# First attention of a gated cross-attention block: output projection ahead of the second bank's scores, reciprocal ahead of normalising x

## The edit

In the first attention (layer 0) TensorE issues the output projection of tile s - 3 between the first and the second bank's scores of tile s + 1; it stood behind the second bank's. VectorE issues the reciprocal of the sums of tile s ahead of the normalisation of x of tile s + 3; it stood behind it. The waits move with their operations, and the second attention's order is as it was.

```diff
                         if ok(s + 1):
                             maximum(s + 1, odd, 2)
+                        if ok(s) and layer == 0:
+                            dve.wait_ge(sum_done, s + 1)
+                            wait(dve, nrm_done, s - 1)
+                            nc.vector.reciprocal(srec[:, par, :], ssum[:, par, :]).then_inc(rec_done, 1)
...
                                                     ALU.subtract, ALU.mult).then_inc(xn_done, 1)
                         if combine and ok(s + 5):
                             add_expert(s + 5, odd, pair + 2 + par, 1)
-                        if ok(s) and layer == 0:
-                            dve.wait_ge(sum_done, s + 1)
-                            wait(dve, nrm_done, s - 1)
-                            nc.vector.reciprocal(srec[:, par, :], ssum[:, par, :]).then_inc(rec_done, 1)
...
                             scores(s + 1, odd, 0, b1)
-                            scores(s + 1, odd, 1, b1)
                         if ok(s - 3) and layer == 0:
                             t = s - 3
                             pe.wait_ge(ot_done, t + 1)
                             for c in range(C):
                                 last = nc.tensor.matmul(pO, OT[:, odd, c, :], wo0[:, c, :], start=(c == 0), stop=(c == C - 1))
                             last.then_inc(out_done, 1)
+                        if ok(s + 1):
+                            scores(s + 1, odd, 1, b1)
```

## What the kernel has to compute

```python
x = x + jnp.tanh(g_xattn[0]) * _L0_xattn_ref(_layernorm(x, axis=-1), ctx_1024, ...)
...
def _L0_xattn_ref(q, c, W_kv, b_kv, W_o, b_o):   # 16 heads of 16 columns
    kv = c @ W_kv + b_kv
    ...
    logits = jnp.einsum('bhqd,bhkd->bhqk', qh, k) * scale
    attn = jax.nn.softmax(logits, axis=-1)
    values = jnp.einsum('bhqk,bhkd->bhqd', attn, v)
    values = values.transpose(0, 2, 1, 3).reshape(Bc, Sq, embed_dim)
    out = values @ W_o + b_o
```

## Where the time went without the edit

| quantity | value |
|---|---|
| time, median of 3 runs | 1224.05 us (1217.31 to 1229.98) |
| time of the profiled execution | 1213.31 us |
| its span | 1211.6 us |
| TensorE busy (matmul) | 1095.3 us, 90% |
| VectorE busy | 785.2 us, 65% |
| ScalarE busy | 666.7 us, 55% |
| GpSimd busy | 539.7 us, 45% |
| in the stretch 120 to 140 us: TensorE, VectorE, ScalarE, GpSimd busy | 17.19, 16.95, 17.25, 14.31 us of 20 |
| granted TensorE clock in that stretch | 1.00 |

### Its profile

How to read it: one execution, slowest core, us unless ns; L and a number is a source line. 1 busy time by engine, 2 the same in 40 slices (tenths; PEclk the granted TensorE clock), 3 DMA queues, 4 the chain that set the end, 5 groups by cost and what they waited for, 6 DMA issues and landing times. The chain is left out here.

```text
span 1211.6 us, 28665 instructions
## 1 busy us (share of the span) xinstructions
PE 1095.3 (90%) x8582; PEld 849.0 (70%) x8583; DVE 785.2 (65%) x1661; ACT 666.7 (55%) x2278; POOL 539.7 (45%) x631
## 2 busy tenths in 40 slices
PE   7688888858779999999999999997999999978898
PEld 3466666645468888888888888784677777755443
DVE  5788888767847554444554544364788888874653
ACT  4888888835335333333333332354888888764453
POOL 5577777666032222221222220326999999731100
PEclk9899999979789999999999999998999999999999
DMA  5440000035333442222222331302111111000112
GB/s 179 147 134 1 1 1 1 1 110 201 108 109 80 108 98 78 65 77 75 78 74 74 78 71 49 120 9 66 36 36 35 32 33 33 19 1 1 35 35 70
DMA packets 93527, 77.48 MB, mean 64 GB/s; under 512 B 49108, under 2 KB 84048, under 8 KB 93329
## 3 DMA queue, kind: packets, MB, share of 16 engines
q1 hardware_dynamic: 86641, 57.93, 16.7%
q0 software_dynamic: 6816, 18.62, 5.6%
HBM read 47.69 MB, written 18.61 MB: 55 GB/s over the span
## 5 line engine op out<-in xcount | busy, mean ns | idle before, releaser
L1450 ACT ACTIVATE work<-banks,b_cols 128x256 f32<-128x256 f32 x312 | 130.7, 470 | 274.9 <-PE banks L1383 274.1
L665 ACT ACTIVATE work<-banks,nmax 128x77 f32<-128x77 f32 x1024 | 271.8, 382 | 0.6 <-issue 0.3
L1402 PE MATMUL banks<-region_b,work 128*128 x1872 | 223.3, 273 | 0.0
L1402 PEld LDWEIGHTS banks<-region_b,work 128*128 128x128 f16 x1872 | 182.3, 98 | 22.0
L1466 DVE CAST work<-work 128x512 f16<-128x512 f32 x156 | 69.6, 446 | 185.5 <-ACT work L1450 185.5
L722 POOL TENSOR_TENSOR work<-work,srec 128x1232 f32<-128x1232 f32 x64 | 143.9, 2249 | 57.0 <-DVE srec L637 32.2
L550 DVE TENSOR_REDUCE smax<-banks 128x6 f32<-128x462 f32 (+1 forms) x192 | 111.7, 584 | 60.1 <-PE banks L753 55.5
L1358 POOL COPY idx_ring<-slot_token 128x2 int32<-128x2 int32 x39 | 7.9, 203 | 291.5 <-issue 237.9
L665 ACT ACTIVATION_READ_ACCUMULATOR work<-banks,nmax 128x1 f32 x512 | 132.1, 259 | 0.0
L753 PE MATMUL banks<-region_a,work 128*128 128x462 f16 (+1 forms) x576 | 116.0, 346 | 12.8 <-ACT work L665 8.7
L1383 PE MATMUL banks<-work,region_a 128*128 128x256 f16 x960 | 116.2, 275 | 9.6 <-DMA work<-work 9.6
(11 more groups left out here) (238 smaller groups left out, 1797.5 us busy)
## 6 DMA issues: line engine op xcount, KB each, us to landing
ys<-work SPq DMA_DIRECT2D x39, 256.0 KB, 2.3
region_a<-in_L_ffn_W SPq DMA_DIRECT2D x31, 256.0 KB, 2.8
region_b<-in_L_ffn_W SPq DMA_DIRECT2D x7, 1024.0 KB, 7.2
x_res<-in_x SPq DMA_DIRECT2D x4, 1024.0 KB, 11.9
xs<-region_b SPq DMA_DIRECT2D x8, 512.0 KB, 3.2
out<-x_res SPq DMA_DIRECT2D x8, 512.0 KB, 2.9
wkv_early<-in_L_xattn_w_kv SPq DMA_DIRECT2D x6, 256.0 KB, 4.1
work<-xs,idx_ring POOLq DMA_INDIRECT x78, 2.9
```

Source lines behind the costliest of these rows:

```text
L665: nc.scalar.activation(S[:, par, h * SK:(h + 1) * SK], pS[:, b, at:at + SK], ACT.Exp, bias=nmax[:, par, h:h + 1], scale=softmax_scale, **s ...
L1402: last = nc.tensor.matmul(pY[:, s, :], hh[:, b, ph, k, s * P:(s + 1) * P], wB[:, bass.ds(e, 1), o:o + D].rearrange("p a m -> p (a m)"), st ...
L1450: nc.scalar.activation(hf[:, b % 2, k * TT:(k + 1) * TT], banks[:, b, k * TT:(k + 1) * TT], ACT.Gelu, bias=b1f[:, bass.ds(e * FC + (2 * b ...
```

## Measured

The edit cost 6.9% of the run time.

The changed kernel takes 1308.26 us (median of 4 runs, 1305.64 to 1311.04) against 1226.69 us for the kernel before, measured beside it (4 runs). The ratio is 1.0692, 95% interval 1.0638 to 1.0746: it is slower by 82 us. The prediction was 1214 us, the other way.

The account below looks back on a forecast made before the run. The prediction took a TensorE-ScalarE loop to set the first attention's 6.7 us step, then a 6.35 us loop through VectorE; about 0.35 us less over about 28 steps, some 10 us: 1224.05 - 10 is 1214 us, range 1204 to 1222.

Parts of the forecast that it names:

- the term of nothing: First attention, GpSimd's normalisation released by the earlier reciprocal: it has slack, so its earlier start was given no gain.
- VectorE's stretch from the second maximum to the low half of x: First attention's steady step: VectorE needs 4.01 us (122.73 to 126.74) to the half that the next first bank's scores need.
- The loop between TensorE and VectorE: First attention: slack before, it becomes the limit with the later second bank, 1.46 + 0.81 + 4.01 + about 0.07 = 6.35 us.
- The forecast of 10 us: First attention: the step falls by about 0.35 us from 6.7 over about 28 steady steps, some 10 us.
- its other loop, through ScalarE: First attention, TensorE and ScalarE: sets the step before; with the projection moved it becomes 2.07 + 2.46 + 1.53 = 6.06 us.
- The way to the other side: VectorE's chain stretches by over 0.35 us a step; 0.2 us net loss gives 1230 us; slower by over 1%: 0.07.

## Review

### Why the prediction was wrong

The main cause of the 82 us: VectorE's scaling of the last four maxima, 0.11 us in the kernel before, takes 2.2 us in each step, because it now starts 0.07 us after GpSimd's 2.26 us normalisation of the probabilities, which the earlier reciprocal has released, and can't run beside it. Keeping every instruction in its place and only making GpSimd wait for that scaling gave 1211.01 us instead of 1308.26.

- **The step that failed.** The prediction said of the reciprocal that it "only changes place inside" VectorE's chain, "0.25 us either way", and that the normalisation released by it has slack, "so I give it nothing". Counting its own duration was right, and that nobody waits for an earlier normalisation was right as well. What failed is the term of nothing for the overlap that this makes: the prediction left out whom the earlier GpSimd instruction meets. VectorE's stretch from the second maximum to the low half of x, 4.01 us in its sum, became 6.02 us. In the kernel before, both operations of this kind that stand at the end of VectorE's step, normalising x and the scaling, started ahead of the normalisation (125.83 and 126.31 us against 126.47 us); the margin was 0.16 us, and it is seen in the trace of before. So is the hold itself, in the second attention: a scaling of four maxima that starts under a normalisation takes 1.28 us there and ends with it. With the reciprocal moved alone the kernel took 1257.97 us (1225.33 beside it).
- **Why 82 us and not 33.** The two moves do not add: the projection alone took 14 us off, the reciprocal alone cost 33 us, both cost 82 us. The projection between the two banks' scores starts the second bank 1.46 us behind the first, where it follows after 0.61 us if nothing stands between. With the held chain the loop is 1.46 + 0.81 + 6.02 + 0.07 = 8.36 us against 0.61 + 0.81 + 6.02 + 0.07 = 7.51 us; the steps whose clock stayed full measured 8.37 us (in the run with matmuls in the hole) and 7.5 to 7.6 us. The longer hole also brought the clock down in most steps, in the trace with the reciprocal alone in about one of five.
- **Which operations are held.** In these traces they are VectorE's operations of one SBUF tensor with scalars, written to SBUF (`tensor_scalar`): 2.2 us for the scaling, 2.50 us for normalising x when that came to stand there. Copies out of PSUM, the high-minus-low subtraction with one input in PSUM and the statistics of x kept their 0.42 us under the same GpSimd instruction. The Trainium skill, "SBUF — State Buffer", section "Who interferes with whom", has the rule: a VectorE operation in a two-port mode, which `tensor_scalar` on SBUF can enter, and a GpSimd operation share a port pair, an exclusive lock, and the later one is fully blocked. The trace agrees that the later one waits to the end: start 131.54 us, end 133.76 us, 0.03 us after GpSimd's end; it does not show the mode or the port. The page says "Whoever issues first gets the shared pair"; here, with VectorE's recorded start 0.10 us ahead, either engine got it.
- **The loop between TensorE and VectorE** was forecast right but for the hold: the second bank's scores 1.46 us behind the first bank's, 4.01 us of VectorE behind that, a step of 6.35 us. With the projection moved alone the step was 6.38 us and the kernel took 1210.99 us (1225.33 beside it); with the added wait it was 6.35 us. The forecast of 10 us for this half measured 9 us by the steps, (6.69 - 6.38) x 28, and 14 us by the medians (interval about 9 to 23 us). In its other loop, through ScalarE, the 1.53 us from the exponentials to the next first bank is 1.56 us by its rows (125.85 to 127.41 us), which changes nothing, as that loop is not the longer one.
- **The way to the other side** was named as VectorE's chain stretching when its waits move, at a net 0.2 us a step and 1230 us. The chain did stretch, from 4.01 us to 6.02 us (second maximum at 128.06 us, low half of x ready at 134.08 us), but by a hold that no semaphore shows, and the net loss was 2.95 us a step.
- **The clock.** The prediction took the granted clock of 1.00 as given. The hold makes a hole of 2.1 to 2.9 us in TensorE in each step, and after most of them the engine worked at 1.2 GHz for several microseconds. In the trace of before, with gaps of about 0.5 us, the granted clock was 1.00 from 60 to 240 us. With ten matmuls put in the hole the clock stayed at 1.00 and the kernel took 1269.28 us: of the 83 us that the steps add up to, 47 come at full clock (57 for the hold, less 10 that the projection gains) and 36 with the fallen clock.
- **What stays open.** With VectorE's scaling put ahead of the earlier reciprocal, and no wait added, executions took from 1214.63 to 1242.45 us. The one that was profiled, the slowest, has three steps in which normalising x was held; that the others differ by the count of such steps is not shown, as they have no trace. Nor is it shown what decides behind which holes the clock falls.

### What to carry to other kernels

An operation that releases another engine moves two things: itself, and the start of what it releases. Before it moves, lay the released instruction's interval over the neighbours of the operation, on both engines, and ask which of them can't run together; a margin of 0.16 us was all that kept 2.2 us a step away here. Where VectorE and GpSimd both work in SBUF, issue all of VectorE's short scalar operations before the semaphore that starts GpSimd's long one, or let GpSimd wait for the last of them. One wait more was worth 97 us here; moving only the scaling ahead left normalising x exposed and gave back 78. And a tiny instruction whose mean duration grows twentyfold while its shape is unchanged has probably not become slow but is held; look for the long instruction on the other engine that ends with it.

### What the runs showed of the hardware

- The hold does not depend on how much the held instruction has to do: 4 numbers a partition waited 2.2 us. It depends on the length of the single GpSimd instruction that it meets: 1.18 us when the normalisation was issued as two of 1.2 us, with VectorE let in between them.
- Either side can lose: at 0.10 or 0.11 us of lead for VectorE, GpSimd's instruction was three times 2.42 us long beside VectorE's 0.41 us, and three times VectorE's was 2.50 us beside GpSimd's 2.25 us. In the first attention VectorE was never held at 0.16 us and more.
- A hole of TensorE did not always bring the clock down. In the changed kernel the granted clock stayed at 1.00 behind an idle time of 2.23 us (matmuls from 211.63 us) and fell behind the next of 2.86 us; with the reciprocal moved alone it fell behind one of 2.00 us (165.40 us) and not behind one of 1.92 us (174.59 us). The same four projection matmuls took 1.03 us at full clock and 1.91 us at the lower one. With holes of 1.7 to 1.9 us (the normalisation in two) it stayed at 1.00 from 100 to 250 us.
